# Large-tap loads cut to the columns that hold taps, corner moves one step later, and an image-major order of x1

**Profile.** The page is one execution under the profiler, slowest core; times in us unless marked ns, Lnnn a source line. Parts: engine busy times, 40 slices in busy tenths (PEclk is TensorE's granted clock), DMA queues, the critical chain, the costliest instruction groups (busy, mean ns, idle before and its releaser), DMA issues. The chain is left out here.

```text
span 1762.2 us, 33594 instructions; the slowest of 8 cores (1736.2 to 1762.2 us)
## 1 busy us (share of the span) xinstructions
PE 1506.2 (85%) x12114; PEld 992.1 (56%) x12114; DVE 1238.6 (70%) x2647; ACT 1088.7 (62%) x1643; POOL 492.4 (28%) x612
## 2 busy tenths in 40 slices
PE   5849799988989889988896787995889987699998
PEld 2327565666656656656664443552666665366665
DVE  6876454566656556656564787988899997488888
ACT  3545444546555555555563555994888887488886
POOL 4000211212121222212123992100455555111110
PEclk9989877889999999999998998997999999599999
DMA  9999888988888888988881000000000000011111
GB/s 244 243 223 208 176 185 183 211 197 203 196 215 186 203 213 186 220 197 196 205 205 34 1 1 1 1 1 1 3 2 3 2 3 3 15 49 54 56 53 56
DMA packets 77958, 204.01 MB, mean 116 GB/s; under 512 B 17204, under 2 KB 36344, under 8 KB 77618
## 3 DMA queue, kind: packets, MB, share of 16 engines
q1 hardware_dynamic: 49756, 106.37, 25.3%
q10 hardware_dynamic: 28038, 95.50, 23.8%
HBM read 169.38 MB, written 4.89 MB: 99 GB/s over the span
## 5 line engine op out<-in xcount | busy, mean ns | idle before, releaser
L538 PE MATMUL p_large<-tile_x,p_matrices 128*128 128x240 f16 (+5 forms) x1440 | 442.9, 308 | 13.5 <-DVE p_matrices L684 13.5
L539 PE MATMUL p_large<-tile_x,p_matrices 128*128 128x240 f16 (+5 forms) x1440 | 442.6, 307 | 0.0
L540 PE MATMUL p_large<-tile_x,p_matrices 128*128 128x240 f16 (+5 forms) x1440 | 441.2, 306 | 0.0
L692 DVE BATCH_NORM_STATS2 p_part<-p_y 128x6 f32<-128x448 f32 x96 | 60.3, 628 | 256.2 <-PE p_means L578 155.9
L511 POOL TENSOR_TENSOR x<-x,p_small_part 128x336 f32<-128x336 f32 x47 | 43.1, 917 | 648.9 <-ACT p_small_part L648 648.9
L538 PEld LDWEIGHTS p_large<-tile_x,p_matrices 128*128 128x128 f16 x1440 | 151.0, 105 | 74.7 <-ACT p_matrices L599 14.2
L599 ACT ACTIVATE p_matrices<-taps 128x1920 f16<-128x1920 f16 x96 | 172.4, 1796 | 16.6 <-issue 15.6
L621 ACT ACTIVATE p_y<-p_large 128x336 f32<-128x336 f32 x96 | 74.7, 778 | 171.9 <-PE p_large L540 171.9
L539 PEld LDWEIGHTS p_large<-tile_x,p_matrices 128*128 128x128 f16 x1440 | 145.8, 101 | 60.4 <-issue 6.2
L540 PEld LDWEIGHTS p_large<-tile_x,p_matrices 128*128 128x128 f16 x1440 | 145.8, 101 | 57.4 <-issue 7.1
L1797 POOL TENSOR_TENSOR a_p_lo<-a_p_f,a_p_hi 128x384 f16<-128x384 f32 x128 | 114.3, 914 | 120.5 <-ACT a_p_f L1648 119.7
(11 more groups left out here) (354 smaller groups left out, 4037.8 us busy)
## 6 DMA issues: line engine op xcount, KB each, us to landing
taps<-lines ACTq DMA_DIRECT2D x186, 480.0 KB, 6.8
x_c<-in_x_tile SPq DMA_DIRECT2D x48, 448.0 KB, 7.7
p_ring_x<-tile_x SPq DMA_DIRECT2D x192, 83.5 KB
m_gates<-gates SPq DMA_DIRECT2D x16, 588.0 KB, 4.5
p_x_in<-in_x_tile SPq DMA_DIRECT2D x20, 448.0 KB, 9.0
x<-in_x_own SPq DMA_DIRECT2D x12, 672.0 KB, 8.3
p_ring_x<-tile_x SPq DMA_DIRECT2D x96, 75.5 KB
p_x_in<-in_x_tile SPq DMA_DIRECT2D x20, 336.0 KB, 10.7
```

The lines of the kernel that those rows point to most:

```text
L538: pe.matmul(out, t_hi, hi, start=first, stop=False)
L539: pe.matmul(out, t_hi, lo, start=False, stop=False)
L540: return pe.matmul(out, t_lo, hi, start=False, stop=last)
```

**Old kernel.**

| | before |
|---|---|
| time, median of 3 runs | 1770.25 us (1765.22 to 1775.03) |
| the profiled execution's own time | 1764.0 us |
| its span on the slowest core (core 3) | 1762.2 us |
| spans of all cores | 1736.2 to 1762.2 us |
| granted TensorE clock, by core | 0.924 to 0.942 |
| PE busy over the span | 1506.2 us (85%) |
| DVE, ACT, POOL busy | 1238.6, 1088.7, 492.4 us |
| 205 to 935 us, within the convolution: PE busy, DMA share | 648.98 of 730 us, 0.86 |

**Reference program.**

```python
def _dw_conv_bn(x, w, gamma, beta):           # depthwise, over the whole batch
    y = conv_general_dilated(x, w, padding=k // 2, feature_group_count=C)
    return (y - mean(y)) * rsqrt(var(y) + EPS) * gamma + beta

# x: (16, 96, 56, 56) f32, w_large: 31x31 per channel, w_small: 5x5 per channel
x = x + _dw_conv_bn(_ln_c(x), w_large, ...) + _dw_conv_bn(_ln_c(x), w_small, ...)
t = tokens(x); x = x + ffn(_ln_t(t))          # binarized weights, per-group absmax
x = x + window_attention(_ln_c(x))            # 7x7 windows, 12 heads
t = tokens(x); x = x + moe(_ln_t(t))          # 4 experts, top 2
```

**Patch.** It has three parts.

1. Large taps. A half of one channel's taps was one transfer of 128 partitions with 48 columns of 40 elements (1920 of float16) each. Now it is two transfers of 64 partitions, each with 38 columns (1520 elements), those that can hold a tap for these partitions. The ten others of a partition are never loaded; GpSimd clears the three buffers once, in the first stage, and the first load waits for that. The semaphore of a buffer counts four transfers instead of two.
2. Corners. `corners_moved` has a lag of `MOVE + 1` instead of `MOVE` and stands first in its step. The corners of pair n are thus issued behind the small taps for the same pair, which they stood ahead of.
3. Order of `x1`. Its columns run image, block row, block column instead of image, block column, block row. The four columns of one tile of tokens are then neighbours in `ffn_first`, where they were 7 apart. The copies out of PSUM (`by_image`, `image_first`) and the host's layout of `x_own` follow.

```diff
+TAP_COLS = 8
+TAP_LOADS = 2 * TC // TAP_COLS
...
     for half in range(2):
-        eng.dma_start(taps[c % RING][:, half, :], bass.AP(lines.tensor, lines.offset + (half * C + c) * LINE,
-                                                          [[STEP, TC], [1, TR], [1, RUN]])).then_inc(t_loaded[c % RING], 16)
+        for k in range(TC // TAP_COLS):
+            first = TC - (k + 1) * TAP_COLS + 1
+            filled = slice(first * STEP, (first + KL + TAP_COLS - 1) * STEP)
+            at = lines.offset + (half * C + c) * LINE + (k * TAP_COLS + first) * STEP
+            eng.dma_start(taps[c % RING][k * TAP_COLS * TR:(k + 1) * TAP_COLS * TR, half, filled],
+                          bass.AP(lines.tensor, at, [[STEP, TAP_COLS], [1, TR], [1, filled.stop - filled.start]])).then_inc(t_loaded[c % RING], 16)
...
+            sp.wait_ge(taps_cleared, RING)
             load_taps(sp, lines, channel_buffers, 0)
...
             pool.memset(tile_x[:], 0.0).then_inc(tiles_set, 1)
+            for t in taps_of_ring:
+                pool.memset(t[:], 0.0).then_inc(taps_cleared, 1)
...
-        by_image = lambda t, j: t[:, 0:COLS].rearrange("p (q b) -> p q b", b=B)[:, j.start * RBLOCKS:j.stop * RBLOCKS]
-        image_first = lambda t, j: t.rearrange("p (b q) -> p q b", b=B)[:, j.start * RBLOCKS:j.stop * RBLOCKS]
+        by_image = lambda t, j: t[:, 0:COLS].rearrange("p (j i b) -> p b i j", i=RBLOCKS, b=B)[:, :, :, j]
+        image_first = lambda t, j: t.rearrange("p (b i j) -> p b i j", b=B, j=CBLOCKS)[:, :, :, j]
...
-            staggered(C, [(first_of_pair(load_next), MOVE), (first_of_pair(lambda n: edges_moved(sp, n)), MOVE), (end_of_pair(lambda n: corners_moved(sp, n)), MOVE), (load_rest, MOMENTS),
+            staggered(C, [(end_of_pair(lambda n: corners_moved(sp, n)), MOVE + 1), (first_of_pair(load_next), MOVE), (first_of_pair(lambda n: edges_moved(sp, n)), MOVE), (load_rest, MOMENTS),
                           (end_of_pair(load_next_small_taps), MOMENTS)])
...
-                act.wait_ge(t_loaded[c % RING], 32 * (c // RING + 1))
+                act.wait_ge(t_loaded[c % RING], 16 * TAP_LOADS * (c // RING + 1))
...
-                cols = slice(tile_columns(t)[0], tile_columns(t)[-1] + 1, RBLOCKS)
+                cols = slice(t * TCOLS, (t + 1) * TCOLS)
...
-                    mm = pe.transpose(back[:, p, k * PIX:(k + 1) * PIX], x1[:, :, tile_columns(t)[k]], ident[:])
+                    mm = pe.transpose(back[:, p, k * PIX:(k + 1) * PIX], x1[:, :, t * TCOLS + k], ident[:])
...
-        first = tiles[0:SLOTS].transpose(1, 5, 3, 0, 4, 2).reshape(C // X1_CHUNK, X1_CHUNK, PIX, SCOLS)
+        first = tiles[0:SLOTS].transpose(1, 5, 3, 0, 2, 4).reshape(C // X1_CHUNK, X1_CHUNK, PIX, SCOLS)
```

More of the change, by code:

```diff
@@ L195, in norm_statistics @@
         ffn, attention = (prepare(nc, ctx) for prepare in (prepare_ffn, prepare_attention))
+        taps_cleared, taps_of_ring = sem("p1_taps_cleared"), channel_buffers[1]
         block = ctx.enter_context(nc.Block())
@@ L680, in low_of @@
             def low_of(c):
-                dve.wait_ge(t_loaded[c % RING], 32 * (c // RING + 1))
+                dve.wait_ge(t_loaded[c % RING], 16 * TAP_LOADS * (c // RING + 1))
                 before(dve, large_made, c - 1)
@@ L875, in by_pixel @@
     return t.rearrange("c (r q) -> c r q", q=HW)
[L878 to L882, removed]
 def own_tile(t):
@@ L977, in scale @@
                 pool.tensor_tensor(norm[:, t % NRING], cent[:, t % 2],
-                                   rstd[:, tile_columns(t)[0]:tile_columns(t)[-1] + 1:RBLOCKS].unsqueeze(2).broadcast_to([PIX, TCOLS, C]),
+                                   rstd[:, t * TCOLS:(t + 1) * TCOLS].unsqueeze(2).broadcast_to([PIX, TCOLS, C]),
                                    ALU.mult).then_inc(scaled, 1)
```

**Predicted.** The prediction took SyncE's serial queue to set the convolution's pace, and TensorE's work after the change. 52 us there plus 3 us in ffn_first gave 1770 - 55 = 1715 us, range 1682 to 1750.

**Outcome.** Run time went down by 3.5%.

The kernel after takes 1708.67 us (median of 4 runs, lowest 1705.69) against 1769.08 us before. The ratio is 0.965 (95% interval 0.9613 to 0.9687), some 60 us less. Runs in which the cores of one die showed a lower granted clock and took longer are in no ratio here (one of these four, 1746.97 us, and three of the six of the kernel with the order of x1 alone, whose time is given as the median of the other three).

What follows compares the result with a forecast made beforehand.

Steps and rivals of the forecast that it cites:

- The order of the queue: Convolution: small taps issued behind the edges, some 7.5 us earlier; nearly all of TensorE's 85.7 us of waits go.
- The smaller tap transfers: Large taps of the convolution: about a fifth off the largest stream, to help a little; no separate gain in us given.
- the two extra issues a channel: ScalarE's queue in the convolution: the added issues of tap transfers fall in idle time of ScalarE.
- The clock: Convolution: granted clock falls without waits; mean about 0.90 gives back 65 us, 0.87 gives 40; 52 us taken.
- a granted clock of 0.81: Convolution, strongest way to no gain: clock settles there without waits, 180 matmuls in 30 us against 184, about 1785 us.
- The rate that the sum used: Convolution: 200 matmuls in 30 us at mean clock about 0.90, 9% above 184, over some 800 us.
- The first feed-forward layer: ffn_first, where TensorE waits 32.0 us for GpSimd: contiguous columns may shorten the centring, 3 us taken.
- The sum: Whole kernel: 52 us from the convolution and 3 us from ffn_first make 55 us, 1770 to 1715 us.

**Why the prediction was right or wrong.**

**What made the kernel faster.** SyncE's queue held the convolution up. It issued the copies of a pair's edges, waited about 5 us for them to land, issued the corners, and only then the small taps, for which TensorE stood still 85.7 us in all. Moving the corners behind the small taps, with nothing else changed, took 1693.2 us against 1769.1 (ratio 0.958). The image-major order of x1 alone gave 0.990, and what the traces show of it lies in the first feed-forward layer, 14 us shorter. The narrow taps, as the change loads them, took 29 us of this back, since their queue then hardly ever had more than eight packets under way at once: without them the other two parts reach 1679.7 us, with them 1708.7.

**The order of the queue: right in cause, not in what was left.** The prediction said that nearly all of the 85.7 us of waits go once the small taps are issued some 7.5 us earlier. The waits for the small taps did go, to 10.2 us after. But the small kernel also needs the corners, which now come last, and TensorE came to wait for those: with the corners' move alone it stood still 45.6 us at the same matmul in 205 to 800 us, where it had been 63.7, and all these waits of over 1 us but one ended 0.09 us after the last corner had landed. The prediction moved one transfer behind another and asked only when the first would land. On the mean of the cores TensorE's idle time in this stretch fell from 71.0 to 41.2 us with the corners' move alone, and to 54.3 with the whole change. The gain was larger than forecast all the same: the prediction kept 52 us for the convolution, and the corners' move alone shortened it by 66 us (start of the last channel's small kernel, mean of the cores, 940.0 to 873.8). Some 40 us of this are the shorter idle time (an estimate: 29.8 us in 595, over the some 820 us of convolution); a higher clock, told below, goes with the rest.

**The smaller tap transfers: the step that failed.** The prediction said that taking a fifth off the largest stream, the loads of the large kernels' taps, would "help a little", and that the two extra issues a channel fall in idle time of ScalarE. The split was not free. Narrow taps alone made the kernel 2.1% slower (1808.1 us). Two comparisons show that it is the split: all 48 columns in two transfers of 64 partitions took 1830.7 us where one transfer of 128 partitions took 1679.7, and 38 columns in one transfer took 1618.0 us where two took 1708.7. That it is not only the number of issues shows at an equal number: two transfers of 38 columns took 1708.7 us and two of 48 took 1830.7, so the time hangs on what flows. What share the issuing has was not measured. Each of the two has 8 as the outermost size of its source, where the single one has 16. The Trainium skill, page "DMA: Bandwidth & Descriptors", section "Why a DMA increments its semaphore by 16 and not by 1", says that a transfer issued as these are uses the largest number of engines up to 16 that divides the outermost size of both sides, the lowest-numbered ones. By that rule the taps ran on the same 8 engines every time. The runs agree with it in two ways. Twice the share that the taps' queue has of sixteen engines, plus the share of SyncE's queue (2 x 31.8% + 38.4%), makes 102% of the time for such a half in the kernel after, and 101% with 48 columns. And more than eight packets of large taps were under way at once in 1.6% of the time in the kernel after, where one transfer of 38 columns had more than eight in 46%. No row shows one engine, so which eight carried the load was not seen. The mean DMA share hid it: it fell from 0.87 to 0.71, while ScalarE came to wait 151.2 us for taps that it had never waited for.

**The clock: the wrong way round.** The prediction cut the 85.7 us of waits to a gain of 52, because the granted clock would fall to about 0.90 on the mean once the waits are gone. It rose. These are means of the eight cores in 205 to 800 us; a clock of 1 is 2.4 GHz:

| kernel | TensorE idle, of 595 us | granted clock | matmuls |
|---|---|---|---|
| all 48 columns in two transfers | 111.6 | 0.923 | 3246 |
| narrow taps in two transfers, alone | 93.7 | 0.917 | 3404 |
| before | 71.0 | 0.946 | 3592 |
| after | 54.3 | 0.965 | 3799 |
| corners later, alone | 41.2 | 0.966 | 3922 |
| 38 columns in one transfer | 5.3 | 0.994 | 4289 |

It is the waits that lowered the clock. On the slowest core before, the clock fell to its lower level (0.50, that is 1.2 GHz) ten times in this stretch, and each time TensorE had just stood still, or still did, for 2.6 to 5.1 us. One of these waits, and the stretch behind it (length, then busy time and counts of TensorE, its weight loads, VectorE, ScalarE and GpSimd, then the granted clock, the DMA share and GB/s):

```profile
590.00:593.80 3.80, 0.00 (x0) 0.00 (x0) 0.05 (x1) 1.29 (x4) 2.94 (x5) 1.00 1.01 199
594.50:597.90 3.40, 3.40 (x13) 1.76 (x12) 1.75 (x3) 1.83 (x3) 0.18 (x1) 0.50 0.10 30
```

In the 38-column kernel with one transfer TensorE ran through without such a wait, and kept the full clock:

```profile
321.00:829.00 508.00, 504.67 (x3686) 367.42 (x3684) 383.22 (x835) 298.07 (x496) 136.41 (x216) 1.00 0.85 201
```

So a wait cost more than its own length, and the clock was a gain to add and not one to take off. The prediction built on a granted clock of 0.81, which TensorE had in fully busy stretches of the slowest core between 190 and 350 us. One more core had it then; the other six had means of 0.94 to 0.96 from 205 to 400 us at the same work. It seems that at 0.81 TensorE was slow enough for nothing to come late, and that this is why those stretches had no waits. What lowered the clock of those two cores the runs do not show. The rate that the sum used, 200 matmuls in 30 us against 184, was near the measured 191.5 after against 181.1 before, but by luck: it took a low clock and no waits, and there were a higher clock and waits.

**The first feed-forward layer: right in direction, far too small.** The prediction took 3 us for the centring over neighbouring columns. One call fell from 1577 to 866 ns, and the time from the first to the last call from 99.9 to 80.3 us. To the end of the layer the gain was 14 us (96.5 us from the first centring, for 110.8). The groups of GpSimd there, before and then after:

```profile
L970 POOL TENSOR_TENSOR f_cent<-x,f_mean 128x384 f32<-128x384 f32 x42 | 66.3, 1581 | 3.2
```

```profile
L973 POOL TENSOR_TENSOR f_cent<-x,f_mean 128x384 f32<-128x384 f32 x42 | 36.5, 871 | 3.2
```

Before, centring and scaling (1581 + 832 ns) for 42 tiles make 101 us, the time from the first call to the last: GpSimd set the pace, and a saving there counts in full until VectorE takes over, with 1547 + 609 ns a tile after, 91 us for 42. The prediction looked only at TensorE's 32.0 us of waits, and had not priced the stride. The Trainium skill, page "GPSIMD Engine Reference", section "Performance pitfalls for Q7 kernels", gives, for kernels that run on GpSimd's own Q7 cores, about 50% more per element for SBUF reads whose step is over 8 bytes. The step was 28 bytes and is 4 now; the call had cost 82% more here, so the sign agrees and the measurement is larger.

**The sum.** 1715 us predicted, 1708.7 measured. The terms were off in opposite directions: on the mean of the cores the convolution gave 33 us instead of 52, and the first layer 14 us instead of 3. The 33 us are themselves two errors, as the corners' move gave more than forecast and the taps took some of it back. That makes 47 us, near the 49 by which the mean span fell; the slowest core, which the time is taken from, gained 60. The total is close by chance, not because its terms were right.

**Open.** How the narrow taps would do in one transfer of full width with every tap in place was not tried: the 38 columns differ between the two halves of the partitions. Nor was it tried what they bring with the corners at their old place. Whether the corners, for which TensorE now waits, can be issued earlier without holding up the small taps was not tried either.

**What to carry to other kernels.**

Before splitting a transfer look at the outermost size of both its sides, and not only at its bytes: with 8 in place of 16 the same rows cost this kernel 91 us (38 columns) and 151 us (48 columns) while the mean DMA share went down. In a serial issue queue put what waits for an earlier transfer behind what is ready, and then ask when the one that was put back will land: here TensorE came to wait for it. Where the clock falls behind waits, as it did here, a wait costs more than its own length. A stage's pace is read from its busiest engine (busy time over the stage's length), and a saving there is worth its full size until the next engine takes over; the waits of the engine that you watch give less.

**What the runs showed of the hardware.**

- TensorE's granted clock fell to 0.50 behind waits of 2.6 to 5.1 us (ten times in 205 to 800 us on the slowest core before), and stayed at 1.00 from 321 to 829 us where TensorE was busy 504.67 of 508 us.
- A transfer whose source had 8 as its outermost size kept more than eight packets of its queue under way in 1.6% of the time, one with 16 in 46% (38 columns each).
- Transfers of one queue can delay those of the other while the mean share of the DMA engines falls (0.87 to 0.65): with only the narrow two-part taps added, the waits for the small taps, on SyncE's queue, grew from 85.7 to 140.6 us.
- GpSimd's subtraction over 384 elements took 1577 ns with a step of 28 bytes in what it reads and 866 ns with 4, the output's step unchanged.
- ScalarE's copy of 336 elements out of PSUM took 787 ns when consecutive elements were written 112 bytes apart, and 488 ns when they are written in runs of three neighbours, though PSUM is then read with a step of 448 bytes in place of neighbours. The step of the write mattered and the step of the read did not show:

```profile
L621 ACT ACTIVATE p_y_small<-p_small x96: 777/787/861, 133.7 to 956.0; 128x336 f32<-128x336 f32 x96
```

```profile
L631 ACT ACTIVATE p_y_small<-p_small x96: 451/488/516, 133.9 to 905.2; 128x336 f32<-128x336 f32 x96
```

The first is the kernel before and the second the kernel after (ns of the shortest, median and longest, first and last start), each on its core 3.
